# First attention of a fused vision tower on one core: another order of its front and its end

### What does this kernel compute?

```python
x = layernorm(einsum('bchpwq,dcpq->bhwd', patches, patch_w) + patch_b) + pe
def ff(y):
    return gelu(y @ ff1_w + ff1_b) @ ff2_w + ff2_b
def sparse_attn(y):                      # windows of 64 tokens, 12 heads of 16
    q, k, v = heads(y @ qkv_w + qkv_b)
    a = softmax(einsum('bwqhd,bwkhd->bwhqk', q, k) * dh ** -0.5)
    return einsum('bwhqk,bwkhd->bwqhd', a, v) @ proj_w + proj_b
identity = x
x = sparse_attn(ff(x)) + identity
x = ff(x) + x
...
W0 = w_fc * C0        # mixed weights of the last feed-forward; C0, C1 from alpha_e, alpha_r
W1 = w_proj * C1
```

### Which lines change?

The first half's queries are computed by chunk of the input, so the first products wait for one chunk only; keys, mixing products and the maximum of the attention's weights come in another order. The second half's feed-forward output is read out earlier on both engines, and its queries are started after all scores of the first half. In the second half the probabilities of the first half are turned behind the first scores, the contexts come after all scores, and fourteen hold products go: six in the first half, two ahead of the contexts of the second, six ahead of the next feed-forward. The second half's contexts, turned blocks and projections are cut into single pieces. The low part of the output weight, `low_weights(pj_hl, ...)`, moves behind the first contexts on VectorE. The amount of arithmetic is otherwise the same.

```diff
@@ -82,24 +82,29 @@
-    t += ff2(0) + qkv(0)[:4]
-    t += [("mixA", i) for i in range(4)] + [("mixB", i) for i in range(3)] + [("mixC",)] + red("win") + qkv(0)[4:]
+    t += ff2(0) + qkv(0)[:2] + [("mixA", i) for i in range(4)] + red("win")
+    t += qkv(0)[2:3] + [("mixB", i) for i in range(3)] + [("mixC",)] + qkv(0)[3:]
...
-    t += score(0, 0) + ff2(1)[:1] + score(0, 2) + ff2(1)[1:] + red("mix") + score(0, 4) + qkv(1)
+    t += score(0, 0) + ff2(1)[:1] + score(0, 2) + ff2(1)[1:] + score(0, 4) + qkv(1)[:2] + red("mix") + qkv(1)[2:]
...
+    def turned(h):
+        return [("oT", h, c) for c in range(CHUNKS)]
+
     def projected(h):
-        return [("oT", h, c) for c in range(CHUNKS)] + [("proj", u) for u in (2 * h, 2 * h + 1)]
-
-    t += per_pair("pt", 0) + score(1, 0) + contexts(0) + score(1, 2) + score(1, 4) + projected(0)
-    t += per_pair("pt", 1) + red("x2_0") + contexts(1) + projected(1)
+        return [("proj", u) for u in (2 * h, 2 * h + 1)]
+
+    probabilities, context = per_pair("pt", 1), contexts(1)
+    t += score(1, 0) + per_pair("pt", 0) + score(1, 2) + score(1, 4) + contexts(0)
+    t += probabilities[:4] + turned(0) + probabilities[4:] + projected(0)
+    t += context[:1] + red("x2_0") + context[1:] + turned(1) + projected(1)[:1] + stack("x2T", 0) + projected(1)[1:]
     first, second = ff1("ff1b", 0), ff1("ff1b", 1)
-    t += stack("x2T", 0) + first[:1] + red("x2_1") + first[1:5] + stack("x2T", 1) + first[5:]
+    t += first[:2] + red("x2_1") + first[2:5] + stack("x2T", 1) + first[5:]
     t += second[:3] + [("ff2b", 0)] + second[3:5] + [("ff2b", 1)] + second[5:] + [("ff2b", 2), ("ff2b", 3)]
@@ -495,11 +500,12 @@
-            def qk_out(h):
+            def qk_out(h, between):
                 bank = full(act, "q", h, 1)
                 act.activation(qt[:, 1, half(h)], bank[0:CH, :], ACT.Identity, bias=qk_bias[:, 0:1],
                                scale=DH ** -0.5).then_inc(s["qt1_ready"], 1)
+                between()
...
-            def transposed_out(h):
-                for g in range(PAIRS):
+            def transposed_out(h, pairs):
+                for g in pairs:
                     bank = full(act, "pt", h, g)
                     act.activation(pts[h][:, g, :], bank[:, :], ACT.Copy).then_inc(s["pt_ready"], 1)
@@ -560,35 +566,38 @@
             act.wait_ge(s["kb_ready"], 1)
-            qk_out(0)
-            table(ACT.Exp)
...
-            act.activation(wout16, wout_sb[:], ACT.Identity, scale=sca[0:CH, 3:4]).then_inc(s["wint_ready"], 1)
+
+            def integer_weights():
...
+
+            def mixed_high_weights():
+                act.wait_ge(s["pm_ready"], 1)
+                high_weights(fc_hl, wide_in[:], pm[:, 3:4])
+                high_weights(pj_hl, wide_out[:], pm[:, 4:5])
+
+            qk_out(0, integer_weights)
             exponentials(0, (0, 1))
             copy_score(0, 2)
+            feed_forward_out(1)
             exponentials(0, (3, 2))
-            feed_forward_out(1)
             copy_score(0, 5)
             exponentials(0, (4, 5))
-
-            act.wait_ge(s["pm_ready"], 1)
-            high_weights(fc_hl, wide_in[:], pm[:, 3:4])
-            high_weights(pj_hl, wide_out[:], pm[:, 4:5])
-            qk_out(1)
-            transposed_out(0)
+            qk_out(1, mixed_high_weights)
+            transposed_out(0, range(PAIRS))
             exponentials(1, (0, 1))
             copy_score(1, 2)
-            exponentials(1, (3,))
             copy_score(1, 5)
-            exponentials(1, (2,))
+            exponentials(1, (3, 2, 4, 5))
+            transposed_out(1, range(0, 2))
             context_out(0)
-            exponentials(1, (4, 5))
-            transposed_out(1)
+            transposed_out(1, range(2, PAIRS))
+            table(ACT.Gelu_apprx_tanh)
             context_out(1)
-            table(ACT.Gelu_apprx_tanh)
             stacked("x2T", 0)
@@ -992,14 +1001,25 @@
-            qk_out(0, projection_maxima)
-
+            def integer_scales():
+                gathered("win")
...
+                dve.tensor_scalar(sca[:, 32:33], sca[:, 2:3], TINY, None, ALU.mult)
+
+            def mixed_inner():
+                dve.wait_ge(s["dma_wfc"], 16)
+                for i in range(4):
...
+                    dve.tensor_tensor(w, w, bank[:, 0:384], ALU.mult).then_inc(s["mix_ready"], 1)
+                integer_scales()
+
+            projection_maxima()
+            qk_out(0, mixed_inner)
+
             dve.wait_ge(s["dma_wpj"], 16)
-            for i in range(4):
...
             bank = full(dve, "mixC")
             dve.tensor_tensor(b1_row[:], row["ffn_b_proj"], bank[:, 0:D], ALU.mult).then_inc(s["mix_ready"], 1)
-            gathered("win")
...
-            dve.tensor_scalar(sca[:, 32:33], sca[:, 2:3], TINY, None, ALU.mult)
             values_out(0)
             scores_out(0, (0, 1))
+            feed_forward_out(1)
+            scores_out(0, (2, 3))
             dve.wait_ge(s["wint_ready"], 1)
...
             dve.tensor_reduce(amc[:, 18:19], b0_col[:], AX.X, ALU.max, apply_absolute_value=True).then_inc(s["amax_part"], 1)
-            feed_forward_out(1)
-            scores_out(0, (2, 3))
-
-            gathered("mix")
...
-            dve.tensor_scalar(pm[:, 9:10], pm[:, 7:8], pm[:, 8:9], None, ALU.mult).then_inc(s["pm_ready"], 1)
             scores_out(0, (4, 5))
+
+            def mixed_scales():
+                gathered("mix")
...
+                dve.tensor_scalar(pm[:, 9:10], pm[:, 7:8], pm[:, 8:9], None, ALU.mult).then_inc(s["pm_ready"], 1)
+
+            qk_out(1, mixed_scales)
             low_weights(fc_hl, wide_in[:], pm[:, 3:4], "fcw_ready")
-            low_weights(pj_hl, wide_out[:], pm[:, 4:5], "fcw_ready")
-            qk_out(1)
             values_out(1)
             scores_out(1, (0, 1))
...
+            scores_out(1, (3, 2))
+            scores_out(1, (4, 5))
             context_out(0)
-            scores_out(1, (2, 3))
-            scores_out(1, (4, 5))
+            low_weights(pj_hl, wide_out[:], pm[:, 4:5], "fcw_ready")
             projection_out(0)
             context_out(1)
             split_second(0)
@@ -1514,10 +1531,20 @@
-            def qk(h):
...
+                        to_features(key, (key, h, c), qkv_sb, yt, h, D * "qk".index(key) + CH * c, CH)
+
+            def first_queries():
+                blocks = [begin("q", 0, c, ahead=c) for c in range(CHUNKS)]
+                for i in range(CHUNKS):
+                    pe.wait_ge(s[f"yt{i}_ready"], 1)
+                    for c in range(CHUNKS):
+                        ins = pe.matmul(blocks[c][0:CH, :], qkv_sb[:, i, CH * c:CH * c + CH], yt[:, i, half(0)],
+                                        start=i == 0, stop=i == CHUNKS - 1)
+                        if i == CHUNKS - 1:
+                            end(ins)
...
@@ -1551,22 +1573,23 @@
-            def transposed(h):
-
-                pe.wait_ge(s["exp_ready"], PAIRS * (h + 1))
-                for g in range(PAIRS):
+            EXPONENTIALS = (0, 1, 3, 2, 4, 5)
+
+            def transposed(h, pairs):
+                for g in pairs:
+                    pe.wait_ge(s["exp_ready"], PAIRS * h + EXPONENTIALS.index(g) + 1)
                     bank = begin("pt", h, g)
...
                     end(ins)
-            def window_contexts(h):
-
-                hold_clock(2)
+            def window_contexts(us):
+
+                h = us[0] // 2
                 pe.wait_ge(s["vd_ready"], 2 * h + 2)
                 pe.wait_ge(s["pt_ready"], PAIRS * (h + 1))
-                for u in (2 * h, 2 * h + 1):
...
-            def projection(h):
-                hold_clock(2)
+            def turned(h):
                 pe.wait_ge(s["on_ready"], 2 * h + 2)
...
                     end(ins)
+
+            def projection(us):
                 pe.wait_ge(s["dma_proj"], 16)
-                hold_clock(2)
-                pe.wait_ge(s["ot_ready"], 2 * h + 2)
-                for u in (2 * h, 2 * h + 1):
+                pe.wait_ge(s["ot_ready"], 2 * (us[0] // 2) + 2)
+                for u in us:
                     to_tokens(("proj", u), u, lambda t, c: ot[:, c, 128 * t:128 * t + 128],
                               lambda c: proj_sb[:, c, :], CHUNKS)
-            projected_inputs(0)
-
-
+            first_queries()
             pe.wait_ge(s["mixa_ready"], 1)
...
                               amh[:, 384 * (i % 2):384 * (i % 2) + 384], start=True, stop=True))
+            spread("win")
+            to_features("k", ("k", 0, 0), qkv_sb, yt, 0, D, CH)
             for i in range(3):
...
             bank = begin("mixC")
             end(pe.matmul(bank[:, 0:D], a128[:, :], in_mask[:, 256:256 + D], start=True, stop=True))
-
-            spread("win")
+            to_features("k", ("k", 0, 1), qkv_sb, yt, 0, D + CH, CH)
             values(0)
             window_scores(0, (0, 1))
             pe.wait_ge(s["h_ready"], 2 * FM)
             ff2_features(1, (0,))
             window_scores(0, (2, 3))
```

(118 more changed lines are left out.)

### Where does the old version spend its time?

The page is one execution under the profiler, slowest core; times in us unless marked ns, Lnnn a source line. Parts: engine busy times, 40 slices in busy tenths (PEclk is TensorE's granted clock), DMA queues, the critical chain, the costliest instruction groups (busy, mean ns, idle before and its releaser), DMA issues.

```text
span 268.3 us, 4482 instructions
## 1 busy us (share of the span) xinstructions
PE 209.7 (78%) x1754; PEld 136.2 (51%) x1754; DVE 208.2 (78%) x472; ACT 139.1 (52%) x205; POOL 42.5 (16%) x65
## 2 busy tenths in 40 slices
PE   7999899899989969899988773157297401998985
PEld 3996345366637858754767452113162100443765
DVE  1598999689959663769749999999997688889641
ACT  2024966244273555349543496989982115169520
POOL 6112000500110033020002400038000010245000
PEclk9999999999979999999999797559757955699999
DMA  7996003000000000000000000000000000000002
GB/s 251 412 350 208 7 2 88 0 0 4 0 1 2 2 0 0 5 0 0 2 0 2 1 0 2 0 1 0 1 2 0 0 1 0 2 0 2 29 0 90
DMA packets 4361, 9.88 MB, mean 37 GB/s; under 512 B 569, under 2 KB 2169, under 8 KB 4340
## 3 DMA queue, kind: packets, MB, share of 16 engines
q1 hardware_dynamic: 3908, 9.13, 9.8%
q10 hardware_dynamic: 432, 0.47, 0.5%
HBM read 8.81 MB, written 0.79 MB: 36 GB/s over the span
## 4 chain that ended last, share of the span: by engine, by line
PE 58%; DVE 24%; ACT 9%; issue 5%; POOL 2%; DMA 2%; SPq 0%; DVEq 0%; ACTq 0%
PE bank L1420 12%; PE bank L1431 12%; PE bank L1410 6%; PE bank L1513 6%; PE bank L1369 5%; PE bank L1455 3%; DVE amc L1178 3%; PE bank L1721 3%; PE bank L1577 2%; PE bank L1560 2%; DMA x_sb<-in_x 2%; DVE amc L1096 2%; POOL pt L427 2%; PE bank L1669 2%; PE bank L1383 1%
## 5 line engine op out<-in xcount | busy, mean ns | idle before, releaser
L1431 PE MATMUL bank<-xt,ff_hl 128*128 128x512 f16 x120 | 27.5, 379 | 1.1 <-issue 0.5
L1402 PE MATMUL bank<-const_sb,amc 128*128 128x128 f32 x19 | 5.0, 312 | 25.5 <-DVE amc L1306 12.5
L478 ACT ACTIVATE pt<-bank,cols_sb,pw 128x512 f32<-128x512 f32 x24 | 18.1, 774 | 9.8 <-PE bank L1431 8.2
L817 DVE SCALAR_TENSOR_TENSOR hh<-pt,pw,hh 128x512 f16<-128x512 f32 x24 | 17.1, 746 | 3.2 <-ACT hh L468 2.8
L1431 PEld LDWEIGHTS bank<-xt,ff_hl 128*128 128x128 f16 x120 | 11.3, 98 | 14.9 <-ACT xt L459 1.2
L1369 PE MATMUL bank<-ff_hl,eye 128*128 128x512 f16 x50 | 16.5, 466 | 1.6 <-ACT hh L680 1.6
L1410 PE MATMUL bank<-yt,qkv_sb 96*96 96x512 f32 x32 | 15.9, 653 | 2.1 <-ACT yt L495 1.1
L1479 PE MATMUL bank<-wp_sb,x_sb 128*128 128x192 f32 x96 | 16.2, 328 | 1.1 <-DMA x_sb<-in_x 1.1
L1402 PEld LDWEIGHTS bank<-const_sb,amc 128*128 128x128 f32 x19 | 2.4, 140 | 28.4 <-DVE amc L1306 12.7
L1479 PEld LDWEIGHTS bank<-wp_sb,x_sb 128*128 128x128 f32 x96 | 15.5, 190 | 1.8 <-DMA wp_sb<-in_patch_w 1.0
L1513 PE MATMUL bank<-hh,ff_hl 128*96 128x512 f16 x72 | 16.1, 380 | 0.0
(11 more groups left out here) (257 smaller groups left out, 501.1 us busy)
## 6 DMA issues: line engine op xcount, KB each, us to landing
x_sb<-in_x SPq DMA_DIRECT2D x7, 384.0 KB, 8.0
wide_in<-in_ff_w SPq DMA_DIRECT2D x1, 768.0 KB, 7.6
wide_in<-in_w_fc SPq DMA_DIRECT2D x1, 768.0 KB, 4.3
out<-xr SPq DMA_DIRECT2D x4, 192.0 KB, 2.1
wp_sb<-in_patch_w SPq DMA_DIRECT2D x2, 288.0 KB, 3.7
wide_out<-in_ff_w SPq DMA_DIRECT2D x1, 576.0 KB, 10.4
win_sb<-in_w_in SPq DMA_DIRECT2D x1, 576.0 KB, 14.8
wide_out<-in_w_proj SPq DMA_DIRECT2D x1, 576.0 KB, 3.9
```

Of the source, the lines that this page charges most:

```text
L478: act.activation(g32[:, n % PAIRS, :], bank[:, :], ACT.Gelu_apprx_tanh, bias=bias[:, m:m + 1], scale=scale).then_inc(s["g_ready"], 1)
L817: dve.scalar_tensor_tensor(out=hh[:, 1, m, half(h)], in0=g32[:, n % PAIRS, :], scalar=up, in1=hh[:, 0, m, half(h)], op0=ALU.mult, op1=ALU. ...
L1402: ins = pe.transpose(bank[:, 128 * (j - a):128 * (j - a) + 128], amc[:, j:j + 1].to_broadcast([128, 128]), eye)
L1431: ins = pe.matmul(bank[:, :], w[:, z, c, 128 * m:128 * m + 128], xt[:, k, half(h)], start=n == 0, stop=n == len(products) - 1)
```

### What were the times without the change?

| what | before |
| --- | --- |
| median of 3 runs | 269.27 us (267.84 to 271.18) |
| profiled execution, its own time | 270.19 us |
| its span in the profile | 268.3 us |
| TensorE (PE) busy | 209.7 us, 78% of the span |
| VectorE (DVE) busy | 208.2 us, 78% |
| ScalarE (ACT) busy | 139.1 us, 52% |
| GpSimd (POOL) busy | 42.5 us, 16% |

### Did it help?

The kernel now needs 1.4% less time.

| what | before | after |
| --- | --- | --- |
| median of 6 runs | 269.16 us (267.84 to 272.13) | 264.37 us (263.36 to 265.10) |
| ratio, 95% interval | | 0.986 (0.9824 to 0.9896) |
| profiled execution, its own time | 270.19 us | 264.40 us |
| its span | 268.3 us | 262.6 us |

The account below looks back on a forecast made before the run. TensorE was taken to set the pace in the first attention, busy 28.1 of 31.4 us. Gains of 1.0 + 2.75 + 3.0 - 1.1 = 5.7 us, less 0.9 for clock, gave 264.5 us; range 262.2 to 267.5.

Parts of the forecast that it names:

- Front: Start of the first attention: queries starting on the first input chunk cover TensorE's wait for the second, gaining 1.0 us.
- Middle: Second half's queries: earlier read-out removes the 1.07 us wait and most likely the slow stretch of sixteen products, gaining 2.75 us.
- End: End of the first attention: idle time and fourteen dropped hold products could give some 6 us; half counted, 3.0 us.
- The later maximum: Second half of the first attention: its maximum, spread one block of five products later, costs 1.1 us.
- Clock: Small products, with the holds gone: a slow stretch of clock may open; 0.9 us taken off the gain.
- its low weights off the chain: First attention, VectorE: its low weights move but are not on the chain that ended last; no size given.

### Why the prediction came out right, and where its steps missed

The forecast was 264.5 us in a range of 262.2 to 267.5; measured were 264.37 us, and 262.51 us when the unchanged kernel ran again. The main cause of the gain is that the new order keeps TensorE at work through the first attention. From the first queries to the second feed-forward it took 117.60 - 47.97 = 69.63 us before and 109.98 - 48.68 = 61.30 us after. TensorE's idle time in it fell from 5.70 to 1.58 us, its busy time from 63.93 to 59.72 us: fewer hold products (products that nobody reads), and no stretch at the lower clock. In a second profile of the new order the attention took 61.33 us. Before was profiled once.

- Front. The forecast was 1.0 us for queries that start on the first chunk. It was 1.42: the order of keys and mixing products also took away a wait of 0.28 us for ScalarE's key read, since TensorE is now busy for all of the 12.96 us.
- Middle. The forecast was 2.75 us, the wait of 1.07 us and the slow products behind it; the stretch gained 2.80. The reason given, that the wait goes and with it most likely the slow stretch, is not shown. With the second half's feed-forward output read out earlier by ScalarE, and nothing else changed in the old order, the wait went and the products took 7.11 us, but the kernel took 270.76 us (before 269.06). In its profiled execution TensorE waited for VectorE for 0.20 us only; the gain was lost to the clock, which fell later, among scores and contexts, and stayed at its lower level for over 12 us. And with the wait left in the products took 7.08 us: that was the old order without fourteen hold products, which is the same as before up to that point. So some 1.7 us of the gain, the slow products, belong to the profiled execution of before and need not be in every one. Which other part of the new order keeps the clock up behind the queries was not tried part by part.
- End. Half of about 6 us, 3.0, was undersized: it was 4.11. TensorE's idle time fell from 3.31 to 1.58 us, and its busy time by 2.38; the longest wait, 2.10 us ahead of the first half's projection, is filled with other work. Holds and order belong together. In the new order the fourteen holds cost 2.69 us of the attention when put back. In the old order their removal brought nothing: the wait ahead of that projection grew from 2.10 to 2.97 us, the clock fell to its lower level behind it, the projection took 4.52 us for 2.87, and the kernel took 270.82 us.
- The later maximum. The forecast was a loss of 1.1 us; it was 0.72.
- Clock. The forecast set 0.9 us against a slow stretch among the small products. None came there, the granted clock is 1.00 all through the attention in both profiles of after. The loss came in the second attention, 1.19 us in twelve products that took 5.32 us at a clock of 0.50, and 4.14 us before. That it follows from the change is not shown: when the unchanged kernel ran again they took 4.46 us.
- VectorE. The prediction called its low weights off the chain. That is so in the profile of before and does not hold in the new order: with the low part of the output weight put back ahead of the second half's values the chain ran over it, and the second feed-forward began 1.11 us later.

So the total was met by terms that erred both ways, and that it lay within 0.2 us of the measured median is luck: the attention and the start of the second feed-forward gained 7.6 us, more than the 5.7 foreseen, and the second attention and the start-up took 1.9 us of it in the profiled executions.

The time of the whole kernel is blurred by the second attention, whose clock differs from one execution to the next of the same kernel: the stretch from turning its probabilities to the second round of context maxima took 16.16 us in one profile of after and 14.70 us in another, at granted clocks of 0.62 and 0.75. The two levels are 1.2 and 2.4 GHz. The Trainium skill (TensorE: Matmul & The Clock Gate, What's actually happening) says that the monitor behind the gate runs free of the kernel, so that the point of change varies between runs. The traces agree in so far as one unchanged kernel took 14.70 and 16.16 us; that the monitor is the reason, they do not show. This is also why putting back the low weight (1.11 us in the attention) or the holds (2.69 us) did not show against the first median of 264.37 us: with the low weight put back the kernel took 262.75 us, with the holds put back 264.43 us, and both profiles had the shorter form, 14.71 us. Between these two, run on one chip, the difference of 1.68 us fits the 1.58 us between their attentions. Which of the two forms an execution gets is open: a pure delay of 1.08 us behind the attention left the stretch at 16.07 us in the one execution profiled, the longest of four. The front's 1.42 us was read from the traces only and not tried alone.

### What carries over to other kernels?

Cut both traces at the same work and compare the stretches first: here the changed stretch repeated to 0.03 us, while medians of the same kernel differed by 1.9 us between two sets of runs. Here the hold products were worth their time only while a bare wait stood there: fill the wait with other work and drop them together. Before the waits of one engine are taken away, look up what the next engine still has to do at that point, since it may set the pace: here one low weight on VectorE, off the chain in the old order, cost 1.11 us when it was left at its old place in the new one. And do not count on a slow stretch to go with the wait ahead of it: here the clock fell later, or had not fallen with the wait in place.

### What did the runs show of the hardware?

The granted clock fell to its lower level without a long idle time ahead of it. With nothing changed in the old order but an earlier read-out by ScalarE, TensorE was in one execution busy for 5.81 of the 6.00 us from 86.0 to 92.0 us, with turning, scores and contexts, and yet the clock went down in that stretch, and stayed at 0.50 from 92 to 104 us although TensorE was busy for all of it. Keeping TensorE busy with these products did not keep the clock up there. In the new order the clock stayed at 1.00 all through the attention, with TensorE idle for 1.58 us of it; what makes the difference is not shown.
